# Expert masks from DRAM, multiplied by VectorE and GpSimd, and matmuls ahead of the first transposes

**Profiler page.** How to read it: one execution, slowest core, us unless ns; L and a number is a source line. 1 busy time by engine, 2 the same in 40 slices (tenths; PEclk the granted TensorE clock), 3 DMA queues, 4 the chain that set the end, 5 groups by cost and what they waited for, 6 DMA issues and landing times.

```text
span 1246.7 us, 38964 instructions
## 1 busy us (share of the span) xinstructions
PE 1215.7 (98%) x15776; PEld 789.1 (63%) x15776; DVE 1178.3 (95%) x645; ACT 868.1 (70%) x1987; POOL 1144.7 (92%) x811
## 2 busy tenths in 40 slices
PE   6999999999999999999999999999999999999996
PEld 4367666666666666666666666666666666666665
DVE  8446999999999999999998999999999999999996
ACT  5435777777777677777776777777777777777773
POOL 5437999999999999999998999999999999999996
PEclk9999999999999999999998999999999999999999
DMA  2510000000111010000110100110011101100000
GB/s 79 124 53 18 30 27 36 36 31 23 36 74 37 30 36 36 31 23 36 36 66 28 42 31 27 36 36 30 23 54 57 37 28 36 36 33 24 33 28 18
DMA packets 32980, 47.76 MB, mean 38 GB/s; under 512 B 14368, under 2 KB 18592, under 8 KB 32928
## 3 DMA queue, kind: packets, MB, share of 16 engines
q1 hardware_dynamic: 32496, 46.60, 11.0%
q10 hardware_dynamic: 432, 0.40, 0.1%
HBM read 26.03 MB, written 4.19 MB: 24 GB/s over the span
## 4 chain that ended last, share of the span: by engine, by line
PE 74%; POOL 12%; issue 8%; DVE 2%; ACT 2%; DMA 0%; POOLq 0%; SPq 0%; DVEq 0%; ACTq 0%
PE context_bank L1028 20%; PE normalizers L1039 18%; PE scores L970 18%; PE scores L1000 14%; POOL xnT L485 11%; PE scores L940 2%; PE context_bank L914 1%; PE scores L930 1%; POOL w_sb L490 1%; DVE mx L801 1%; DVE xn L698 0%; POOL newton L463 0%; POOL rr L470 0%; ACT ex L625 0%; DVE ex L817 0%
## 5 line engine op out<-in xcount | busy, mean ns | idle before, releaser
L485 POOL TENSOR_TENSOR xnT<-ex 128x1024 f32<-128x1024 f32 x256 | 618.4, 2416 | 54.7 <-ACT ex L631 54.7
L801 DVE TENSOR_REDUCE mx<-scores 128x128 bf16<-128x2048 f32 x256 | 584.6, 2283 | 20.8 <-PE scores L970 20.7
L809 DVE TENSOR_TENSOR ex<-ex,normalizers 128x2048 f32<-128x2048 f32 x251 | 571.7, 2278 | 6.3 <-ACT normalizers L594 5.9
L1028 PE MATMUL context_bank<-ex,v_st 128*32 128x128 f32 x8192 | 379.2, 282 | 2.0 <-DVE ex L817 1.8
L490 POOL TENSOR_TENSOR w_sb<-xnT 128x512 f32<-128x512 f32 x256 | 327.5, 1279 | 20.1
L970 PE MATMUL scores<-q_st,k_st 72*128 72x128 bf16 x4096 | 325.8, 221 | 3.5 <-ACT ex L625 2.5
L970 PEld LDWEIGHTS scores<-q_st,k_st 72*128 72x128 bf16 x4096 | 231.9, 98 | 114.1 <-issue 91.9
L1039 PE MATMUL normalizers<-w_sb,ident 128*128 128x128 f32 x2048 | 297.0, 288 | 4.3 <-POOL w_sb L490 3.6
L1039 PEld LDWEIGHTS normalizers<-w_sb,ident 128*128 128x128 f32 x2048 | 249.4, 192 | 58.7 <-issue 37.6
L1028 PEld LDWEIGHTS context_bank<-ex,v_st 128*32 128x32 f32 x8192 | 179.2, 109 | 163.7 <-issue 106.3
L1000 PE MATMUL scores<-mx,neg_ident 128*128 128x512 bf16 x1024 | 265.2, 381 | 5.4 <-issue 3.3
(11 more groups left out here) (112 smaller groups left out, 289.1 us busy)
## 6 DMA issues: line engine op xcount, KB each, us to landing
k_st<-k_parts SPq DMA_DIRECT2D x64, 288.0 KB
v_st<-v_pad SPq DMA_DIRECT2D x64, 256.0 KB, 2.4
q_st<-q_parts SPq DMA_DIRECT2D x48, 96.0 KB
k_parts<-ex SPq DMA_DIRECT2D x12, 128.0 KB, 2.3
q_parts<-ex SPq DMA_DIRECT2D x12, 128.0 KB, 2.4
x_sb<-x SPq DMA_DIRECT2D x4, 256.0 KB, 5.2
out<-hid SPq DMA_DIRECT2D x4, 256.0 KB, 2.6
w_sb<-w SPq DMA_DIRECT2D x1, 640.0 KB, 4.0
```

Source lines behind the costliest of these rows:

```text
L485: pool.tensor_tensor(sum2[:, j % 2, :], e[:, 0:1024], e[:, 1024:2048], ALU.add).then_inc(s_pair, 1)
L801: dve.tensor_reduce(mx[:, par, :], all_heads(par), AX.X, ALU.max).then_inc(s_m, 1)
L809: dve.tensor_tensor(e, e, r, ALU.mult).then_inc(s_p, 1)
L1028: ins = pe.matmul(ps_c[32 * jj:32 * jj + 32, P * s:P * s + P], v_st[:, (k // QS) % 2, h, :], ex[:, k % EBUF, P * h:P * h + P], start=False ...
```

**Timings so far.**

- median of 3 executions: 1248.22 us (1247.19 to 1248.38)
- profiled execution, its own time: 1248.47 us
- its span: 1246.7 us
- busy in the span: PE / DVE / POOL / ACT: 98% / 95% / 92% / 70%
- first matmul of the 20 tiles, on the chain of waits: 29.01 us
- first scores of the attention units on that chain: 74.64 us
- issues of the parts of Q and K, chunks 1 to 3: 39.11 to 49.3 us
- transfers of the queries issued after them: from 50.42 us

**Task.**

```python
xn = layernorm(x)                                    # x: 1 x 2048 x 128
# attention: 16 heads of 8; the softmax is over the HEADS (axis=1)
scores = einsum('bhqd,bhkd->bhqk', Q, K) / sqrt(8)
attn   = softmax(scores, axis=1)
att    = einsum('bhqk,bhkd->bhqd', attn, V) @ Wo.T + bo
# routed experts: E = 8, I = 64, K = 2, SI = 128
s = sigmoid(xn @ gate_w.T + lb_bias)
topw, topi = top_k(s, 2);  topw = topw / (sum(topw) + 1e-8)
for e in range(8):
    m     = topi == e
    sel   = m.any(-1)
    wmean = sum(topw * m) / max(count(m), 1)         # one number per expert
    y     = (silu(xn @ gw[e].T) * (xn @ uw[e].T)) @ dw[e].T
    out  += where(sel, y * wmean, 0)
out += (silu(xn @ sgw.T) * (xn @ sup.T)) @ sdw.T      # shared expert
return x + att + out
```

**Modification.** The third matmul of the routed tiles and its pattern far_pat go. The selection is now 0 or 1 in place of -1 or 0; ScalarE copies it to SBUF with the sign turned, since neg_ident transposes it. It is written to DRAM (8 x 2048 bf16) and read back by 8 DMAs, each spreading two experts' rows to 64 partitions each. The masks lie in v_st and in the buffers ex 0 and 1. Their issues stand between the parts of chunk 0 and those of chunks 1 to 3. VectorE multiplies tiles 4 to 11 by their mask, one tile behind, and GpSimd tiles 12 to 19. The routed tiles run by pairs of token chunks. The small routing operations move one or two tiles back. Ahead of the first transposes TensorE runs 20 bf16 matmuls into a bank that nobody reads.

```diff
-FAR = float(2 ** 40)
+WARM = 20
...
+        masks = [v_st[:, :, :, :].bitcast(BF16).rearrange("p i h c -> p (i h c)")] + \
+                [ex[:, i, 1024 * j:1024 * j + 1024].bitcast(BF16) for i, j in ((0, 0), (0, 1), (1, 0))]
...
-        TILES = [(c, SHARED) for c in range(4)] + [(c, p) for c in range(4) for p in range(SHARED)]
-        SUMS, MEANS, SPREAD, FOLD = 7, 7, 9, 12
+        TILES = [(c, SHARED) for c in range(4)] + \
+                [(2 * half + c, p) for half in range(2) for p in range(SHARED) for c in range(2)]
+        HALF = 4 + 2 * SHARED
+        SUMS, MEANS, SPREAD, FOLD = 9, 9, 12, 14
...
# SyncE
-            for c in range(4):
+            parts_out(0)
+            sp.wait_ge(s_selc, 4)
+            sp.dma_start(sel_dram, selT[:, :]).then_inc(s_sd, 16)
+            sp.wait_ge(s_sd, 16)
+            for half in range(2):
+                cols = slice(1024 * half, 1024 * half + 1024)
+                for p in range(SHARED):
+                    if (half, p) == (0, 1):
+                        sp.wait_ge(s_r0, 8)
+                    sp.dma_start(masks[p][:, cols],
+                                 sel_dram[2 * p:2 * p + 2, cols].unsqueeze(1).broadcast_to([2, I, S // 2])
+                                 ).then_inc(s_mk[half][p], 16)
+            for c in range(1, 4):
                 parts_out(c)
...
# SyncE, before values are staged in units 0 to 7
+                            sp.wait_ge(s_hd, 2 * SHARED)
+                            sp.wait_ge(s_hp, 2 * SHARED)
...
# GpSimd, after last_parts(3)
+            for n in range(HALF, len(TILES)):
+                c, p = TILES[n]
+                pool.wait_ge(s_g2, n + 1)
+                pool.wait_ge(s_mk[c // 2][p], 16)
+                pool.tensor_tensor(hid_of(c, p), hid_of(c, p), masks[p][:, 512 * c:512 * c + 512], ALU.mult
+                                   ).then_inc(s_hp, 1)
...
# ScalarE, selection(c)
-                act.copy(selT[:, 512 * c:512 * c + 512], bank[SELT][32 * c:32 * c + E]).then_inc(s_selc, 1)
+                act.activation(selT[:, 512 * c:512 * c + 512], bank[SELT][32 * c:32 * c + E], ACT.Identity,
+                               scale=-1.0).then_inc(s_selc, 1)
...
# ScalarE, before the exponentials of unit 0
+                    act.wait_ge(s_hd, 2 * SHARED)
+                    act.wait_ge(s_hp, 2 * SHARED)
...
# VectorE
+            def masked(n):
+                c, p = TILES[n]
+                dve.wait_ge(s_g2, n + 1)
+                dve.wait_ge(s_mk[c // 2][p], 16)
+                dve.tensor_tensor(hid_of(c, p), hid_of(c, p), masks[p][:, 512 * c:512 * c + 512], ALU.mult
+                                  ).then_inc(s_hd, 1)
...
                 hidden(n)
-                if n == 3:
+                if 4 <= n - 1 < HALF:
+                    masked(n - 1)
+                if n == 5:
...
# TensorE
-            pe.wait_ge(s_const, 1)
+            pe.wait_ge(s_const, 2)
+            for _ in range(WARM):
+                pe.matmul(ps_z[:, :], neg_ident[:, :], neg_ident[:, :].unsqueeze(1).broadcast_to([P, 4, P]),
+                          start=True, stop=True, skip_group_check=True)
...
# TensorE, down_quarter, first of a chunk
+                    if c < 2:
+                        pe.wait_ge(s_hd, 2 * SHARED)
+                    else:
+                        pe.wait_ge(s_hp, 2 * SHARED)
...
# TensorE, tile n
-                gate = pe.matmul(bank[GATE_BANK[n % 3]], w_sb[:, C_G + P * p:C_G + P * p + P], tok,
-                                 start=True, stop=(p == SHARED))
-                if p < SHARED:
-                    pe.wait_ge(s_selc, c + 1)
-                    gate = pe.matmul(bank[GATE_BANK[n % 3]],
-                                     far_pat[:, :, :].rearrange("e b c -> e (b c)")[:, P * p:P * p + P],
-                                     selT[:, 512 * c:512 * c + 512], start=False, stop=True)
-                gate.then_inc(s_gate, 1)
+                pe.matmul(bank[GATE_BANK[n % 3]], w_sb[:, C_G + P * p:C_G + P * p + P], tok,
+                          start=True, stop=True).then_inc(s_gate, 1)
```

More of the change, by code:

```diff
@@ L70, in layer_kernel @@
         k_parts_dram = nc.dram_tensor("k_parts", (KT, PARTS, D, P), BF16, kind="Internal").ap()
+        sel_dram = nc.dram_tensor("selection", (E, S), BF16, kind="Internal").ap()
         q_parts_dram = nc.dram_tensor("q_parts", (KT, PARTS, D, P), BF16, kind="Internal").ap()
@@ L95, in layer_kernel @@
         sel_pat = sb("sel_pat", [E, E, I])
-        far_pat = sb("far_pat", [E, E, I], BF16)
         selT = sb("selT", [E, S], BF16)
@@ L178, in layer_kernel @@
         s_fold = sem("mean_weights_folded")
+        s_sd = sem("selection_in_dram")
+        s_mk = [[sem(f"mask_spread{half}{p}") for p in range(HT - 1)] for half in range(2)]
+        s_hd = sem("masked_by_vector")
+        s_hp = sem("masked_by_gpsimd")
         s_wc = sem("weights_per_hidden_row_copied")
@@ L212, in layer_kernel @@
         s_out = sem("output_written")
-        CONSTS = 7 + E
+        CONSTS = 6 + E
         def wait(eng, s, value):
@@ L371, in two_tiles @@
                     if not isinstance(u, int) or u > 0:
+                        if isinstance(u, int) and u < 2 * BODY:
+                            sp.wait_ge(s_hd, 2 * SHARED)
+                            sp.wait_ge(s_hp, 2 * SHARED)
                         wait(sp, s_pv, u - 2 * QS)
@@ L406, in _ @@
             pool.memset(sel_pat[:, :, :], 0.0).then_inc(s_cst, 1)
-            pool.memset(far_pat[:, :, :], 0.0).then_inc(s_cst, 1)
-            pool.wait_ge(s_cst, 4)
+            pool.wait_ge(s_cst, 3)
             pool.affine_select(out=ident[:, :], in_=ident[:, :], compare_op=ALU.not_equal, fill=1.0,
@@ L416, in _ @@
                                fill=1.0, base=0, pattern=[[-1, E], [0, I]], channel_multiplier=1
-                               ).then_inc(s_const, 1)
-            pool.affine_select(out=far_pat[:, :, :], in_=far_pat[:, :, :], compare_op=ALU.not_equal,
-                               fill=-FAR, base=0, pattern=[[-1, E], [0, I]], channel_multiplier=1
                                ).then_inc(s_const, 1)
@@ L615, in step @@
                 wait(act, s_pv, u - EBUF + 1)
+                if isinstance(u, int) and u == 0:
+                    act.wait_ge(s_hd, 2 * SHARED)
+                    act.wait_ge(s_hp, 2 * SHARED)
                 if isinstance(u, int) and 6 <= u < 8:
@@ L745, in _ @@
             top(rt[:, 7], rs[:, 1], rt[:, 10], 8, 3)
-            dve.scalar_tensor_tensor(sel[:, :, :], rt[:, 6], -1.0, rt[:, 10], ALU.add, ALU.add
-                                     ).then_inc(s_sel, 1)
+            dve.tensor_tensor(sel[:, :, :], rt[:, 6], rt[:, 10], ALU.add).then_inc(s_sel, 1)
             def hidden(n):
                 c, p = TILES[n]
-                if (c, p) == (2, 0):
+                if n == HALF:
                     for cc in range(4):
@@ L777, in _ @@
                     link(dve.tensor_tensor(rs[:, 3], rs[:, 1], rs[:, 5], ALU.mult))
-                if n == 4:
+                if n == 6:
                     link(dve.tensor_tensor(rt[:, 4], rt[:, 6], over_experts(rs[:, 2]), ALU.mult))
@@ L781, in _ @@
                     link(dve.tensor_tensor(rt[:, 8], rt[:, 4], rt[:, 5], ALU.add))
-                if n == 5:
+                if n == 7:
                     dve.wait_ge(s_sel, 1)
@@ L789, in _ @@
                     dve.wait_ge(s_ws, 1)
-                    link(dve.tensor_scalar(wm[:, 0:1], bank[SMALL][0:E, 1:2], float(S), 1.0, ALU.add, ALU.max))
+                    link(dve.tensor_scalar(wm[:, 0:1], bank[SMALL][0:E, 1:2], 1.0, None, ALU.max))
                     link(dve.reciprocal(wm[:, 1:2], wm[:, 0:1]))
```

**Estimate beforehand.** TensorE's work on the 20 tiles, from 29.0 to 74.6 us, was taken to set the attention loop's start. Savings of 8.2 us less 2, 1 and 0.4 given back made about -5 us: 1243.2 us, range 1239.0 to 1247.6.

**Outcome.** The kernel now needs 2.5% more time.

The changed kernel takes 1278.12 us (median of 4 runs, 1277.48 to 1280.92) against 1248.26 us before: ratio 1.0246, 95% interval 1.0234 to 1.0257, so 30 us slower where 5 us faster was forecast. The profiled execution took 1277.48 us, with a span of 1275.4 us.

What follows compares the result with a forecast made beforehand.

Steps and rivals of the forecast that it cites:

- Removed: 16 matmuls of 0.32 us: On TensorE's chain before the attention loop, routed tiles fall from 2.23 to 1.72 us: 16 x 0.51 = 8.2 us saved.
- The masks delay the parts: DMA before the loop: 8 x 256 KB ahead cost up to 10 us; parts land near 58 to 60, stall roughly 1 us or more.
- VectorE falls behind: At tiles 5 to 7, VectorE needs about 10 us where TensorE takes 5.2; banks hide some 3, about 2 us come back.
- The queries move back and still land in time: Query transfers before the attention units move back some 7 us and should still land in time.
- the sum: Total ahead of the attention loop: -8.2 + 2 + 1 + 0.4 = about -5 us.
- GpSimd adds 0.4 us at the end: GpSimd masks a tile in about 1.2 us, less than a tile takes, and adds perhaps 0.4 us behind the last.
- The 20 idle matmuls count 0: Before the normalized rows exist: VectorE holds the chain until 19.4 us and TensorE's clock is full, so 0 gain.
- The way to a slower kernel: Parts land after 62 us and staged queries behind them delay the first attention units: about 1251 us; slower had chance 0.08.

**Why the prediction was wrong.**

It said 1243.2 us, 5 us faster. The kernel took 1278.12 us, 30 us slower. **The main cause is the shape of the mask transfers.** Each spreads two rows of DRAM to 64 partitions each, so its outer dimension is 2, and it runs on 2 of the 16 DMA engines: a share of 0.13 and 49 GB/s. The eight masks took 42 us, the parts of Q and K stood behind them in the same queue (last issue at 90.3 us instead of 48.8), VectorE waited 30.1 us for those parts before the 13th tile, and the attention loop started at 105.4 us instead of 75.6. With each mask cut in two transfers of 64 partitions, the same bytes went at about 207 GB/s and the kernel took 1250.25 us. The cut also doubles the number of transfers; that it is the outer dimension which counts is seen from the transfers of the queries, where number and bytes stayed, the outer dimension went from 3 to 24, and the share rose from 0.19 to 0.82.

- **Removed: 16 matmuls of 0.32 us, and 0.2 us on the matmul behind each, together 8.2 us on the path.** Right. With the matmuls gone and no masking in their place the kernel took 1239.65 us, 8.1 us less, and the loop started 9.3 us earlier.
- **The masks delay the parts by up to 10 us, at 216 GB/s.** This is the step that failed. The order was seen rightly (masks ahead, parts behind, the 13th tile waiting), but the rate was taken from the parts, a transfer of another shape. The masks took 42 us, and the stall of "1 us or more" measured 30.1. Only with the masks cut in two did the delay come out as forecast: the last parts landed at 59.8 us (forecast 58 to 60), VectorE waited 3.8 us for them, and TensorE did not stop. The trace of before had the warning: the staged queries, whose outer dimension is 3, ran at a share of 0.19 and 76 GB/s, which is 3 engines of 16. The Trainium skill, "DMA: Bandwidth & Descriptors", section "Rules for kernel authors", says that "an outermost dim of size c < 16" confines a transfer to at most c engines. By that rule, the shares of 0.13 and 0.19 agree with c of 2 and 3.
- **VectorE falls behind and gives back about 2 us.** Right in kind and near in size. With the masks cut in two, TensorE stood 2.23 and 0.24 us for VectorE; small routing operations of 16 columns took 1.1 us beside GpSimd. What was not forecast: the granted clock then fell to 0.56 to 0.59 for some 4 us.
- **The queries move back and still land in time.** Wrong, though hidden behind the main cause. With the masks cut in two, the loop's first maximum came 5.1 us earlier than before, as the sum had it, and in the profiled execution all but 0.3 us of it was lost again within one unit: TensorE waited 3.1 us for queries at a DMA share of 0.19, then ran at a clock of 0.56. With the masks cut in two and the same bytes of the first block's queries moved with an outer dimension of 24 (other rows of Q, so that only the time counts) the share was 0.82 and the kernel took 1244.10 us, 0.3% under the kernel before.
- **GpSimd adds 0.4 us at the end.** Not seen. Its last multiplication ended at 71.6 us with the masks cut in two, and the down projections began at 74.0, after the queries.
- **The 20 idle matmuls count 0.** Right: added to the kernel before they gave 1247.89 us against 1247.79. They shorten the first projections of K and Q from 2.90 to 1.88 us, but until 19.2 us the chain is on VectorE.
- **The way to a slower kernel**, parts after 62 us and late queries, was named, but priced at 1251 us and given 0.08, since the masks' own rate was never in doubt.

One thing stays open. The profiled execution with the masks cut in two was the fastest of its ten, so the profile does not show the 5 us that separate it from the median. The mean granted clock of those ten runs was 0.989 to 0.994, where the 25 runs of the kernel before had 0.994 to 0.997. More stretches at half clock may be the cause, but the mean does not show it: the profiled execution with the reshaped queries had 0.990 and took 1244.34 us, and the mean counts the low clock of stretches in which TensorE only waits (the change itself: 0.50 from 70 to 92 us, with TensorE idle). No run isolates the cause.

**What to carry to other kernels.**

Before pricing a transfer by the rate of another, compare their outer dimensions, and look at the share: a DMA share of 0.13 or 0.19 in the profile is 2 or 3 engines' worth of 16, which is how both copies with an outer dimension of 2 or 3 looked here. Cutting the one by rows of DRAM and giving the other an outer dimension of 24 raised the shares to 0.63 and 0.82. Here the slow transfers cost most through what stood behind them in the same queue: 30.1 us of waiting for the parts, against 8.5 us for the masks themselves. When a stage is made shorter, check next the transfers that feed the stage after it, for they may have had just the slack that is being removed.

**What the runs showed of the hardware.**

- An issue on SyncE's queue took 0.54 us for the parts and 0.6 us for a half mask, but 5.15 us for a mask of 2 engines once several were under way, which is 256 KB at 51 GB/s: the queue then issued no faster than the masks moved. The first of the parts behind them was issued at 69.39 us, and from 42 to 74 us the share stood at 0.13.
- Waits of TensorE of 2 to 3 us were followed by stretches at a granted clock of 0.50 to 0.59, that is at or near the lower of its two levels, 1.2 GHz. With the masks cut in two, after 2.23 us idle the clock was 0.56 from 52 to 54 us, and after 3.10 us idle 0.56 from 74 to 76. Not every such wait did it: the change itself stood 2.92 us before 52.6 us and kept 1.00. "TensorE: Matmul & The Clock Gate" in the Trainium skill, section "HAM oscillation — how this bites in real kernels", tells of a kernel whose waits for data bring the lower clock again and again. The 3.10 us wait and the 0.56 behind it agree with it.
- A fall of the clock between 20 and 28 us came in some profiled executions and not in others, with the 20 idle matmuls ahead (the change, the kernel before with them) and without them (the change without them). What brings it on stays open; on the median those matmuls change nothing (1247.89 us against 1247.79).
